# VectorE's weighted rows spread in threes and fours over a round, and two stores issued ahead of the expert weights' reload

**Trace summary.** One profiled execution on the slowest core, in us unless ns is written; L12 is line 12 of the kernel. 1 busy time (PEld: TensorE's weight loads), 2 busy tenths in 40 slices (PEclk: granted clock), 3 DMA queues, 4 the chain that ended last, 5 costly groups with the idle time before them and its releaser, 6 DMA issues. The chain is left out here.

```text
span 1898.0 us, 31334 instructions
## 1 busy us (share of the span) xinstructions
PE 1538.1 (81%) x8322; PEld 1114.7 (59%) x8323; DVE 1085.0 (57%) x3306; ACT 670.5 (35%) x1328; POOL 1080.9 (57%) x1139
## 2 busy tenths in 40 slices
PE   5868699999999705777777856699999998998880
PEld 5653288888888503444444632288888886444440
DVE  5879734444444455668888749734444443566664
ACT  3319634444444202233333317634444443100000
POOL 2100177777777477777771000177777774777776
PEclk8769899999999857798888868899999999999995
DMA  8500066666666533333331084066666665333334
GB/s 296 142 12 1 20 183 206 205 205 202 204 208 203 170 97 100 90 104 109 107 107 39 23 274 95 23 187 208 199 205 206 208 203 174 115 116 116 116 116 127
DMA packets 148822, 271.45 MB, mean 143 GB/s; under 512 B 23303, under 2 KB 110282, under 8 KB 147405
## 3 DMA queue, kind: packets, MB, share of 16 engines
q0 software_dynamic: 52224, 142.68, 26.6%
q1 hardware_dynamic: 96524, 127.95, 21.1%
HBM read 178.13 MB, written 92.41 MB: 143 GB/s over the span
## 5 line engine op out<-in xcount | busy, mean ns | idle before, releaser
L524 POOL DMA_INDIRECT work<-xn_dram,idx x608 | 574.8, 945 | 547.7 <-DVE idx L1039 345.1
L538 POOL DMA_INDIRECT wd<-y_dram,pos_u x256 | 274.1, 1071 | 96.7 <-issue 64.6
L1479 PE MATMUL bank<-wd,work 64*128 x1216 | 303.3, 390 | 2.0 <-ACT work L630 1.8
L1460 PE MATMUL bank<-wgu,work 128*128 x2432 | 300.3, 278 | 2.2 <-DVE work L1045 1.9
L1460 PEld LDWEIGHTS bank<-wgu,work 128*128 128x128 f32 x2432 | 286.8, 194 | 3.6 <-issue 3.6
L538 POOL DMA_INDIRECT work<-y_dram,pos_u x224 | 213.5, 953 | 87.5 <-issue 54.5
L1052 DVE SCALAR_TENSOR_TENSOR work<-work,bank 128x256 f32<-128x256 f32 x152 | 64.0, 421 | 334.7 <-ACT work L625 334.7
L1479 PEld LDWEIGHTS bank<-wd,work 64*128 64x128 f32 x1216 | 215.8, 187 | 53.8 <-issue 27.5
L1441 PE MATMUL bank<-ident,work 128*128 128x128 f32 x1216 | 160.5, 276 | 21.9 <-DMA work<-xn_dram,idx 21.9
L1060 DVE COPY work<-bank 128x512 f32<-128x512 f32 x152 | 105.2, 692 | 127.0 <-PE bank L1479 127.0
L1093 DVE SCALAR_TENSOR_TENSOR x<-work,w,x 128x256 f32<-128x256 f32 x224 | 103.3, 482 | 104.1 <-DMA work<-y_dram,pos_u 103.8
(11 more groups left out here) (193 smaller groups left out, 1987.6 us busy)
## 6 DMA issues: line engine op xcount, KB each, us to landing
y_dram<-work SPq DMA_DIRECT2D x304, 256.0 KB, 2.6
wgu<-in_gate_up SPq DMA_DIRECT2D x8, 2048.0 KB, 10.5
work<-xn_dram,idx POOLq DMA_INDIRECT x608, 3.7
xn_dram<-work SPq DMA_DIRECT2D x16, 512.0 KB, 3.5
wd<-in_down SPq DMA_DIRECT2D x4, 2048.0 KB, 22.0
wd<-y_dram,pos_u POOLq DMA_INDIRECT x256, 2.8
result<-x SPq DMA_DIRECT2D x8, 512.0 KB, 3.4
wd<-in_down SPq DMA_DIRECT2D x1, 4080.0 KB, 37.2
```

The source lines that it names most:

```text
L524: nc.gpsimd.indirect_dma_start(out=xg[t % RING], out_offset=None, in_=xn_dram, in_offset=bass.IndirectOffsetOnAxis(ap=idx[:, t:t + 1], axis=0)
L538: nc.gpsimd.indirect_dma_start(out=yb[f][i % ring], out_offset=None, in_=y_dram, in_offset=bass.IndirectOffsetOnAxis(ap=pos_u[:, at_col:at ...
L1460: i = nc.tensor.matmul(gu_ps[par][:, t * P:(t + 1) * P], eT[par][:, k, t * P:(t + 1) * P], wgu4[:, k, bass.DynSlice(e, 2, step=2), :], sta ...
L1479: i = nc.tensor.matmul(y_ps[t // 2][:, (t % 2) * H:(t % 2 + 1) * H], aT[par][0:I, t * P:(t + 1) * P], wd4[0:I, :, bass.DynSlice(e, 2, step ...
```

**Timings so far.**

| | before |
|---|---|
| time, median of three runs | 1893.96 us |
| time of the profiled execution, and its span | 1899.7 us, 1898.0 us |
| mean granted TensorE clock | 0.891 |
| VectorE busy / GpSimd busy / TensorE busy | 57% / 57% / 81% |
| VectorE adding gathered rows in attention, 256 of them | 107.1 us, 478 ns each |
| VectorE waiting for those gathers, whole stretch / from 700 us on | 38.9 us / 20.2 us |
| VectorE's waits from 860 to 1010 us | 7.8 us for ScalarE's tanh of u (6 times), 7.5 for the output product (4), 4.2 for the exp and tanh of keys and values (6), 1.4 for the shared expert (3), 0.8 for attention's output (1), 0.6 for its own statistics (3); none for gathers |
| issue to landing of the last `xn_dram` store | 35.3 us |
| issue to landing of the last load of down weights (4080 KB) | 37.2 us |
| DMA issues of the six reloads | 1096.33 and 1098.44 us |
| VectorE, positions of the second sort begin | 1140.14 us |

**Computes.**

```python
x = x + 0.5 * ffn(layernorm(x))          # router, top 8 of 64 experts, shared expert
# attention, per chunk of 512 tokens
q = k = x_n @ Wqk + bqk; v = silu(x_n @ Wv + bv); u = silu(x_n @ Wu + bu)
kv  = einsum('bhnd,bhne->bhde', elu(k), v)
out = einsum('bhnd,bhde->bhne', elu(q), kv)
x = x + (u * layernorm(out) * g + b_ln) @ Wo + bo      # u gates the whole normed row
x = x + 0.5 * ffn(layernorm(x))
# ffn, routed part
top_vals, top_idx = top_k(softmax(h @ router_w.T), 8); top_vals /= sum(top_vals)
out = sum over the 8 chosen e of top_vals[e] * (silu(g_e) * u_e) @ wd[e].T
```

**Change tried.** In SyncE's order, the last chunk's `xn_dram` store and the `comb_dram` store (with its wait for `comb_ready`) go ahead of the six weight loads. On VectorE the gathered rows of a round, taken before in runs of 4, 4, 8 and 16, are taken at nine or ten places, three or four at a time, one of them between the two halves of `add_product`; of a round's 32 rows three are left for the next round's top. `router_weights` moves from the round's end to the next round's top, `slot_weights` to behind `u_rows(b + 1, 0)`, and `router_comb` ahead of `add_shared`. The waits that these need move with them.

```diff
--- before.py
+++ after.py
@@ -434,14 +434,14 @@
             sp.wait_ge(eT_in_psum, KH * NB)
             for n in range(NCH, 2 * NCH - 1):
                 store_xn(n)
+            store_xn(2 * NCH - 1)
+            sp.wait_ge(comb_ready, 1)
+            sp.dma_start(comb_dram, expo.rearrange("p j n -> p (j n)")).then_inc(comb_stored, 16)
             sp.wait_ge(x_mixed, NCH)
             for i in range(4):
                 load_gu(i, 4, w_reloaded)
             for i in range(2):
                 load_d(i, w_reloaded)
-            store_xn(2 * NCH - 1)
-            sp.wait_ge(comb_ready, 1)
-            sp.dma_start(comb_dram, expo.rearrange("p j n -> p (j n)")).then_inc(comb_stored, 16)
 
             sp.dma_start(wd[I:P, 0:E * H - I], down[:, I:E * H]).then_inc(odd_loaded, 16)
             experts(1)
@@ -803,10 +803,13 @@
                 for j in range(TT):
                     nc.vector.bn_aggr(mean_var[:, j, :], stats[:, j, :]).then_inc(stats_ready, 1)
 
+
+            STEPS = 8
+            SORTS = 2 * TT + 4
+
             def router_top(n):
                 dve.wait_ge(lgs_ready, 2 * n + 2)
-                dve.wait_ge(v8_step, SORTS * n)
-                dve.wait_ge(w8_ready, n)
+                dve.wait_ge(weight_step, STEPS * min(n, NCH + CHUNKS[1]))
                 for j in range(TT):
                     nc.vector.max(top[:, j, :], lgs[:, j, 0:E]).then_inc(top_done, 1)
                 dve.wait_ge(top_done, TT * (n + 1))
@@ -820,11 +823,11 @@
                     dve.wait_ge(ranked, n - 1)
                 nc.vector.tensor_tensor(mask[n % 2], lgs[:, :, 0:E], repl, ALU.not_equal).then_inc(mask_ready, 1)
 
-            STEPS = 8
-
             def router_weights(n, c):
 
                 s0 = STEPS * n
+                dve.wait_ge(v8_step, SORTS * n)
+                dve.wait_ge(w8_ready, n)
                 dve.wait_ge(exp_ready, n + 1)
                 dve.wait_ge(mask_ready, n + 1)
                 nc.vector.tensor_tensor(repl, expo, mask[n % 2], ALU.mult).then_inc(weight_step, 1)
@@ -858,8 +862,6 @@
                 dve.wait_ge(comb_step, 4)
                 nc.vector.tensor_tensor(expo, repl, top_rec[:, :, None].broadcast_to([P, TT, E]), ALU.mult
                                         ).then_inc(comb_ready, 1)
-
-            SORTS = 2 * TT + 4
 
             def slot_weights(n, c):
                 s0 = SORTS * n
@@ -1238,8 +1240,10 @@
                         nc.vector.tensor_tensor(gT[:, k, :], gT[:, k, :], u_gate[b % 2][:, k, :], ALU.mult
                                                 ).then_inc(gT_ready, 1)
 
-                def add_product(b):
+                def add_product(b, rows_between=0):
                     for h in range(2):
+                        if h:
+                            combine_to(at_row[0] + rows_between)
                         dve.wait_ge(ao_in_psum, 2 * b + h + 1)
                         i = nc.vector.tensor_tensor(flat(b, h), end_ps[h][:, :], flat(b, h), ALU.add)
                     i.then_inc(x_mixed, 1)
@@ -1261,11 +1265,13 @@
                 for b in range(NCH + 3):
                     second = NCH + b - 2
                     routes = 0 <= b - 2 < NCH
+                    behind = 0 <= b - 3 < CHUNKS[1]
+                    r = (b + 2) * FULL
                     if b < NCH:
                         rows(b, TT - 1)
-                    if 0 <= b - 3 < CHUNKS[1]:
-                        slot_weights(second - 1, b - 3)
-                    combine_to((b + 2) * FULL)
+                    if behind:
+                        router_weights(second - 1, b - 3)
+                    combine_to(r)
                     if b < NCH:
                         mask_kv(b)
                     if b + 1 < NCH:
@@ -1275,33 +1281,36 @@
                     if b < NCH:
                         out_stats(b)
                         norms(b + 1)
-                    if 0 <= b - 1 < NCH:
-                        add_product(b - 1)
                     if routes:
                         router_top(second)
+                    combine_to(r + 4)
                     if 0 <= b - 1 < NCH:
+                        add_product(b - 1, 3)
                         second_norms(b - 1)
-                    combine_to((b + 2) * FULL + 4)
                     if b + 1 < NCH:
+                        combine_to(r + 9)
                         rows(b + 1, 0)
+                        combine_to(r + 12)
                         rows(b + 1, 1)
+                        combine_to(r + 15)
                         u_rows(b + 1, 0)
+                    if behind:
+                        slot_weights(second - 1, b - 3)
                     if routes and b - 2 < CHUNKS[1]:
                         ranks(second, b - 2)
                     if b + 1 < NCH:
+                        combine_to(r + 18)
                         rows(b + 1, 2)
+                    if routes and b - 2 >= CHUNKS[1]:
+                        router_comb(second)
                     if 0 <= b - 3:
                         add_shared(second - 1, b - 3)
                     if b + 1 < NCH:
+                        combine_to(r + 22)
                         u_rows(b + 1, 1)
-                    combine_to((b + 2) * FULL + FULL // 4)
                     if routes:
-                        if b - 2 < CHUNKS[1]:
-                            router_weights(second, b - 2)
-                        else:
-                            router_comb(second)
                         shared_gate(second)
-                    combine_to((b + 2) * FULL + FULL // 2)
+                    combine_to(r + FULL - 3)
 
             def last_chunk():
```

**After the run.** The edit saved 1.7% of the run time.

The changed kernel takes 1863.4 us, the kernel before 1895.7 us: a ratio of 0.983 (95% interval 0.981 to 0.985), 32 us less.

A forecast was written before the change was run, and what follows sets the result against it. VectorE was taken as the limit from 860 us on, gathers in the first rounds, the store at the end. Savings 11 + 7.8 + 1.7 = 20.5 us, some expected lost, gave likeliest 1875 us, range 1867 to 1885.

The forecast's parts named there:

- VectorE, not the gathers, limits the late rounds: Attention rounds from 860 us on: VectorE never waits for a gathered row and is itself the limit, 47.8 us a round.
- VectorE could catch up with the gathers and no further: End of the rounds: last gather lands at 1009 us, last row added at 1024.7; 11 us of that gap expected back.
- GpSimd's end stands, since the ring doesn't hold it up: GpSimd's last gather: starts at 1006.2 us, lands about 1009, and stays there because the buffer ring does not delay GpSimd.
- 15.7 us as the most that the spread could give: Rounds with rows: spreading rows can save at most 1024.7 - 1009, about 15.7 us.
- nothing changes in the first rounds, where the gathers set the pace: First attention rounds with rows: gathers set the pace there, so spreading the rows changes nothing.
- the last chunk's store behind 12 MB of weights costs 7.8 us: End of attention: the store lands 35.3 us after issue, VectorE idles 7.83 us before the positions; storing first saves 7.8 us.
- The later reload: Weights start nearly 30 us later, 1124 instead of 1096, need some 65 us, and stay hidden before experts after 1220.
- moving the comb work ahead of the shared expert's addition takes 1.7 us off the end: End of attention: the last comb work fills a wait of 4.5 us and takes about 1.7 us off.
- 11 us in the rounds: Rounds with rows: short runs in front of waits save 3.5 to 4 us a round over some three rounds.
- The strongest way to slower: Rows waiting for gathers grow six rounds 2.5 us each, reload takes back 7.8 us: about 1907 us; slower overall 0.03.

**Why the prediction had the direction right and the size too small.**

A row here is one VectorE instruction that adds a gathered tile to `x`; GpSimd issues the gathers, and six rounds of the attention's pipeline hold 32 rows each. The kernel took 1895.7 us before and 1863.4 after, against a forecast of 1875 (1867 to 1885).

**The main cause: VectorE takes its 32 rows of a round in short runs, where it would have waited.** This fills its waits, and it lets GpSimd's gathers through sooner. With the rows spread and the stores first, but `router_weights`, `slot_weights` and `router_comb` left where they had been, the kernel took 1862.6 us, as the whole change did (1863.4). With the rows put back in runs of 4, 4, 8 and 16 and all else of the change kept it took 1877.4, 14.0 us more (11 by the ratios to the kernel before). In the six rounds with rows VectorE's waits for ScalarE and TensorE results fall from about 52 us (23.4 + 13.3 for exp and tanh, 10.5 + 3.4 + 1.4 for products) to about 20, and the rounds from 280.3 to 256.2 us.

The filling isn't the spread's alone. With the rows in runs, the moves of the router's steps brought the seventh round's start from 18.5 to 6.1 us behind the last gather's start; only the gathers stayed slow, 352.5 us from first to last. Either way VectorE nearly catches up with the gathers (8.8 us behind with the spread and these three steps left in place); only the spread also shortens them, to 340.3 us. One move was in each of these kernels, with rows in runs or spread, and was never tried alone: `router_top`, which now stands ahead of `add_product` and its wait for the output product. How much of the filled waits is its work stays open.

**That VectorE, not the gathers, limits the late rounds: right.** With half of the gathers left out the last two rounds with rows of the kernel before still took 47.7 us each, against 47.8.

**That VectorE could catch up with the gathers and no further: right.** The seventh round began 18.5 us behind the last gather's start, and begins 5.5 us behind it now: 13.0 us, where 11 were forecast. With half of the gathers left out the same change was worth 31.4 us over the six rounds instead of 24.1.

**That GpSimd's end stands, since the ring doesn't hold it up: wrong, and the step that put the time outside the range.** The prediction read the gathers' span as fixed, because the ring of buffers did not hold them up, and took 15.7 us as the most that the spread could give. But the delay was inside the gathers: median 946 ns, mean 1071, longest 4173. While VectorE adds rows back to back, a gather can take longer, and some ended only behind the run. With the whole change the mean is 1030 ns and the gathers run over 340.3 us instead of 350.9. That alone is 10.6 us, and the time is 3.6 us below the range. The proof by itself: one short wait behind every fourth row, in the kernel before with the same rows at the same places, brought 350.9 down to 337.2 us. Scatter is smaller: where only the stores were moved the gathers took 347.6 us.

In the kernel before, the two longest gathers within the six rounds are both of 4.05 us. Here is one of them in GpSimd's timeline, and then the run beside it in VectorE's:

```profile
826.17 1.16 POOL L538 DMA_INDIRECT wd<-y_dram,pos_u  x1 [0.30 <-DVE x L1093]
827.63 4.05 POOL L538 DMA_INDIRECT wd<-y_dram,pos_u  x1 [0.30 <-DVE x L1093]
831.99 0.94 POOL L538 DMA_INDIRECT wd<-y_dram,pos_u  x1 [0.30 <-issue]
```

```profile
825.63 5.23 DVE L1093 SCALAR_TENSOR_TENSOR x<-wd,w,x 128x256 f32<-128x256 f32 x13
```

The gather begins inside the run and ends at 831.68 us, 0.8 us behind the run's end. It is 3.1 us longer than the median, far more than the 0.4 us of one row.

The Trainium skill, SBUF — State Buffer, section Who interferes with whom, says that a VectorE instruction with two inputs in SBUF contends with a GpSimd instruction that reads SBUF. The trace agrees with contention of this kind: a row has two SBUF inputs, a gather reads its offsets from `pos_u` in SBUF, and gathers of 2.87 and 4.05 us stand beside runs of 16 and 13 rows. Which port or lock it is, or whether a row with one SBUF input would do the same, no run here shows.

**That nothing changes in the first rounds, where the gathers set the pace: wrong, from the same step.** They went from 46.3, 45.7 and 44.6 us to 44.6, 41.1 and 41.2, 9.7 us in all. That the gathers set the pace there holds (with the short waits alone, which made the gathers faster, the first two were 42.8 and 41.5), and just for this a faster pace of the gathers shortens them. With the rows put back in runs, and the gathers as slow as before, the first two were 45.6 and 45.9; the third was 42.5, so part of its gain came from the router's moves.

**That the last chunk's store behind 12 MB of weights costs 7.8 us: right.** With the stores first as the only edit the kernel took 1890.2 us against 1898.6, and the 7.83 us of idle time ahead of the positions were gone. The later reload stayed hidden: with the whole change the last weights landed at 1157 us, the second experts' first store came at 1205.

**That moving the comb work ahead of the shared expert's addition takes 1.7 us off the end: not shown.** From the seventh round's start to the positions it was 115.5 us before, 107.5 with the stores alone, 105.5 with the whole change, and 103.6 with the comb work in its old place, so with the rows spread the move isn't what the last 2 us came from. The work did go into the wait for the shared expert, which fell from 10.5 to 6.3 us in this stretch; but the wait for ScalarE ahead of `router_top`, of which the prediction says nothing, rose from 3.5 to 8.8. With the rows in runs, all the router's moves together took the stretch from 107.5 to 103.5 us.

In sum: forecast 11 us in the rounds, 7.8 for the store, 1.7 for the comb work. Measured from attention's start to the positions 33.7 us: 24.1 in the six rounds less 0.4 lost ahead of them, and 10.0 behind them. The 23.7 up to the seventh round are 10.6 by the gathers' shorter span, 13.0 by less lag behind the last, and a rest of 0.1. The strongest way to slower, rows that wait for their gathers and hold TensorE up, is there but small: waits for gathers rose from 9.1 to 17.2 us in the six rounds, in pieces of at most 1.8 us, and 15.1 us of them stand in the first three rounds, where the gathers set the pace before the change too.

**What to carry to other kernels.**

Small independent pieces of work on an in-order engine go in front of its waits for other engines, a few at a time. When several moves fill the same waits, take each out by itself before one of them is given the credit. Before an engine's end is taken as fixed, compare the mean and the longest of its instructions with their median: a delay inside an instruction shows as busy time and not as a wait. A small store that something waits for goes ahead of large loads that nobody needs yet.

**What the runs showed of the hardware.**

- An indirect gather issued by GpSimd takes 0.94 to 0.95 us when VectorE leaves it alone, and up to 4.45 us beside an unbroken run of VectorE instructions with two SBUF inputs (in the kernel before 4.17 beside 8 rows, 4.05 beside 13 and 2.87 beside 16; 4.45 beside 12 in the changed kernel with the rows put back in runs). A wait of VectorE for its own last row behind every fourth cut the mean from 1071 to 1017 ns, with as many rows. A gather beside a run of four rows and the work behind it still took 2.26 us in the changed kernel.
- Such breaks cost VectorE little: the late rounds grew from 48.1, 47.8 and 47.8 us to 48.3, 48.0 and 48.1, with some eight of them in each.
- A 512 KB store issued behind 12 MB of loads from the same engine took 35.3 us to land, and 2.9 us without them ahead; a 128 KB store 16.2 and 1.7 us.
